# Four differences of the down weights' parts: from two in the routing stage and two in the expert phase to all four in the expert phase's first three tiles

## The diff under test

No difference is made in the routing stage. In the expert phase VectorE makes `w2[0]` and `w2[1]` in step 0, `w2[2]` in step 1 and `w2[3]` in step 2, each time after the low part of the next tile's input and ahead of the step's own multiplication. The first down product (TensorE's step 2) waits for all four.

```diff
-SPLIT_EARLY = 2
...
             dve.wait_ge(hi_done, len(w2))
-            for w in w2[0:SPLIT_EARLY]:
-                nc.vector.tensor_tensor(w[:, :, D:2 * D], w[:, :, D:2 * D].bitcast(F32), w[:, :, 0:D].bitcast(F32), ALU.subtract)
...
             def down(i, e):
                 if i.fixed and i.n == 0:
-                    pe.wait_ge(w2_split, FB - SPLIT_EARLY)
+                    pe.wait_ge(w2_split, FB)
...
             def step(i):
                 if (i + 1).exists():
                     low_h(i + 1)
-                if i.fixed and i.n < FB - SPLIT_EARLY:
-                    split_w2(w2[SPLIT_EARLY + i.n])
+                if i.fixed and i.n < FB - 1:
+                    for fb in (0, 1) if i.n == 0 else (i.n + 1,):
+                        split_w2(w2[fb])
                 multiply(i)
```

## What the kernel has to compute

```python
x = x + ga * attention(layernorm(x) * (1 + ca) + sa)
h = layernorm(x) * (1 + cb) + sb
weights, selected = phi_routing(h @ gate_w.T)          # two experts per token
for e in range(8):
    a = silu(h @ w1[e].T) * (h @ w3[e].T)
    out = out + wte[:, e:e+1] * (a @ w2[e].T)          # w2: the down weights
x = x + gb * out
```

## Where the time went without the edit

| | before |
|---|---|
| median of 3 | 639.5 us |
| lowest, highest | 638.82, 640.78 us |
| profiled execution | 639.21 us, span 637.3 us |
| PE busy | 552.9 us (87%) |
| DVE busy | 486.4 us (76%) |
| ACT busy | 397.1 us (62%) |
| POOL busy | 309.7 us (49%) |
| TensorE clock, mean granted | 0.960 |

### Profiler output for the unedited kernel

One profiled execution on the slowest core, in us unless ns is written; L12 is line 12 of the kernel. 1 busy time (PEld: TensorE's weight loads), 2 busy tenths in 40 slices (PEclk: granted clock), 3 DMA queues, 4 the chain that ended last, 5 costly groups with the idle time before them and its releaser, 6 DMA issues. The chain is left out here.

```text
span 637.3 us, 15145 instructions
## 1 busy us (share of the span) xinstructions
PE 552.9 (87%) x4019; PEld 354.9 (56%) x4063; DVE 486.4 (76%) x1532; ACT 397.1 (62%) x742; POOL 309.7 (49%) x532
## 2 busy tenths in 40 slices
PE   5685899999999898999998877899999999999910
PEld 3452444443444344444433744788888888888810
DVE  8997988988888888888863887887666666666627
ACT  3671677767777676766677787455555555555534
POOL 3000634656656474534455001666777777667310
PEclk9985999999999999999999989999999999999965
DMA  7284386434333442313212640111111111111159
GB/s 215 89 265 143 122 268 198 150 101 139 116 119 115 132 135 80 117 52 120 84 56 70 164 132 10 39 47 46 43 50 45 41 45 49 42 45 48 33 153 255
DMA packets 69656, 66.48 MB, mean 104 GB/s; under 512 B 9176, under 2 KB 58856, under 8 KB 69592
## 3 DMA queue, kind: packets, MB, share of 16 engines
q1 hardware_dynamic: 64320, 55.86, 28.6%
q0 software_dynamic: 4576, 9.38, 5.2%
q10 hardware_dynamic: 712, 0.66, 0.3%
HBM read 35.55 MB, written 30.18 MB: 103 GB/s over the span
## 5 line engine op out<-in xcount | busy, mean ns | idle before, releaser
L550 DVE CUSTOM_DVE_ANT_0 b_unused<-b_max_ps,above 128x512 bf16<-128x512 f32 (+2 forms) x384 | 182.1, 510 | 28.7 <-PE b_max_ps L608 18.9
L725 ACT ACTIVATE b_probs<-b_ab_ps 128x1024 f32<-128x1024 f32 x128 | 130.5, 1021 | 64.7 <-PE b_ab_ps L632 64.4
L772 POOL TENSOR_SCALAR_AFFINE_SELECT b_probs<-b_probs 128x256 f32<-128x256 f32 (+1 forms) x320 | 106.7, 361 | 110.1 <-ACT b_probs L725 102.1
L608 PE MATMUL b_max_ps<-k_own,q_pack 128*128 128x384 bf16 (+3 forms) x493 | 119.2, 306 | 15.9 <-DVE b_row_max L550 8.7
L608 PEld LDWEIGHTS b_max_ps<-k_own,q_pack 128*128 128x128 bf16 x512 | 42.7, 98 | 107.2 <-DVE b_row_max L550 83.5
L662 PE MATMUL b_o_ps<-b_probs,v_aug 128*32 128x512 f32 (+3 forms) x1024 | 94.8, 444 | 1.3 <-POOL b_probs L772 0.8
L1351 POOL DMA_INDIRECT y_rows<-d_y,dst x71 | 70.2, 989 | 47.2 <-DVE d_y L1527 40.4
L1513 DVE TENSOR_TENSOR d_g<-d_silu,d_ps 128x512 f32<-128x512 f32 x71 | 48.8, 688 | 42.3 <-ACT d_silu L1458 26.2
L1345 POOL DMA_INDIRECT h_ring<-h_rows,src x70 | 68.9, 984 | 22.6 <-issue 18.3
L632 PE MATMUL b_ab_ps<-q_pack,k_own 128*128 128x128 bf16 (+2 forms) x360 | 71.2, 303 | 7.2 <-DVE b_row_max L550 5.0
L1464 ACT ACTIVATE d_g_hi<-d_ps 128x512 fp32r<-128x512 f32 x71 | 42.5, 598 | 39.5 <-PE d_ps L1396 39.5
(11 more groups left out here) (229 smaller groups left out, 991.5 us busy)
## 6 DMA issues: line engine op xcount, KB each, us to landing
sums<-out_T SPq DMA_DIRECT2D x32, 256.0 KB, 2.1
q_pack<-q_rows SPq DMA_DIRECT2D x64, 98.0 KB
k_rows<-pieces SPq DMA_DIRECT2D x24, 256.0 KB, 3.1
q_rows<-pieces SPq DMA_DIRECT2D x24, 256.0 KB, 3.2
k_own<-k_rows SPq DMA_DIRECT2D x64, 96.0 KB
b_raw<-in_w_T SPq DMA_DIRECT2D x16, 256.0 KB, 3.7
scratch<-sums SPq DMA_DIRECT2D x9, 256.0 KB, 3.4
x<-in_x SPq DMA_DIRECT2D x4, 512.0 KB, 4.7
```

The source lines that it names most:

```text
L550: last = nc.vector.tensor_tensor_reduce(unused[:, at, c:c + n], max_ps[at][:, c:c + n], above[:, L - n:L], 1.0, -LOWEST, ALU.add, ALU.max, ...
L608: last = nc.tensor.matmul(bank[:, c:c + 128 * (i + 1)], q_pack[:, gv, j // 2, i * 128:(i + 1) * 128], k_own[:, gv, j, 0:128 * (i + 1)], st ...
L725: nc.scalar.activation(probs[:, g % 2, j // 2, 1024 * (j % 2):1024 * (j % 2 + 1)], ab_ps[:, 1024 * (j % 2):1024 * (j % 2 + 1)], ACT.Exp, s ...
L772: nc.gpsimd.affine_select(out=p, in_=p, pattern=pattern, compare_op=ALU.is_ge, fill=0.0, base=0, channel_multiplier=-1).then_inc(masked, 1)
```

## Forecast, written ahead of the run

VectorE was taken to bound the routing stage's end and the first three tiles, TensorE the rest from tile 0's down product. The sum 2.55 - 1.44 = +1.1 us gave 640.3 us, range 638.6 to 642.2.

## Timing with the edit

Run time stayed within half a per cent, up by 0.4%.

| | before | after |
|---|---|---|
| median | 639.33 us (12 executions, 638.37 to 640.78) | 641.81 us (12 executions, 640.61 to 643.2) |
| ratio | | 1.004, 95% interval 1.0029 to 1.005 |
| profiled execution | 639.21 us, span 637.3 us | 642.64 us, span 640.7 us |
| PE busy | 552.9 us | 556.1 us |
| DVE busy | 486.4 us | 486.4 us |

The changed kernel is 2.48 us slower (641.81 - 639.33). VectorE does the same work in the same busy time.

A forecast was written before the change was run, and what follows sets the result against it.

The forecast's parts named there:

- its cost: Expert phase, tiles 0 and 2: one more difference each on VectorE (1.22 us) starts the first down product 2.55 us later.
- its gain: End of the routing stage: without VectorE's two differences ScalarE ends last and the expert phase starts 1.44 us earlier.
- its likeliest verdict: Whole kernel: time within 0.3% of the kernel before, chance 0.70; slower by over 0.3% had 0.24, faster 0.06.
- such a delay stays to the end: From tile 0's down product on TensorE is the bound, so the 2.55 us shift stays to the end.
- The hope: Between the stages: a gap of about 1.0 us may keep the clock up, up to 1.7 us earlier, 1 us surviving.
- The fear: Ahead of the first down product: a new TensorE wait of some 2 us lowers the clock, 1.7 us more, about 642.2 us.

## Review

### Why the prediction was right in its cost and wrong in its gain

**The outcome and its main cause.** The kernel went from 639.33 to 641.81 us, 2.48 us slower. The forecast was 640.3 us with a range of 638.6 to 642.2 us; the range held the time, but its likeliest verdict, no change beyond 0.3%, did not come: the ratio is 1.004 (1.0029 to 1.005). The main cause is that the two moved differences of 1.22 us each now stand in VectorE's queue in tiles 0 and 2, where TensorE waits for VectorE, and delay the first down product by 2.58 us; and that leaving the routing stage gave back almost nothing. With both placed ahead of the first low part of h (the remainder of a tile's input), where VectorE waits anyway, the kernel took 639.04 us, ratio 0.9993 to the kernel before.

**The cost was sized rightly.** The prediction added two differences to VectorE's chain and put the first down product 2.55 us later on the phase's own clock. (Its own working, 407.10 + 1.22 + 1.22 = 409.54 against 406.93, gives 2.61 us.) Two traces at the full clock, one with the two differences left out and one with all four made in the tiles and TensorE's pause filled with idle products, show 2.58 us: 1.14 us from tile 0 and 1.44 us from tile 2. The second difference in tile 0 alone cost 1.23 us in the medians. The tile-2 difference costs more than its own 1.22 us because the first down product used to start 0.12 us after the start of the low part of h for tile 3, without waiting for it, and now starts only behind the difference that follows this low part. The prediction also said that such a delay stays to the end, and it does: from the second down product to the last takes 197.9 to 198.2 us in all eight profiles.

**The gain was the step that failed.** The prediction read that VectorE finished last in the routing stage, that the next to finish was ScalarE 1.44 us earlier, and took these 1.44 us as gained. It counted only what engines do. The first gather, the transfer that fetches the tokens of tile 0, had been issued at 392.29 in that stage and landed at 394.98, 0.26 us before VectorE's end. The stage ends when this has landed too. In the changed kernel the gather lands at 394.54 and the phase starts at 394.87, 1.51 us after ScalarE's end. With the gather issued in the next phase instead, the phase started 0.28 us after ScalarE's end. So the differences had been nearly free where they were: with them left out entirely the kernel took 638.97 us, ratio 0.9998 (0.9987 to 1.0008). The corrected sum is 2.58 - 0.2 = 2.4 us, against 2.48 measured.

**The clock came out on the bad side in the profiled execution.** The prediction named two ways. The hope was that a shorter pause between the stages, 1.0 us, would keep the clock up; the pause stayed at 2.25 us because the boundary stayed. The fear was that the new pause ahead of the first down product would lower the clock at a price of 1.7 us. In the profiled execution it did: TensorE waited 1.69 us, the granted clock was 0.50 (the 1.2 GHz level) in the next 3.3 us, and the second down product followed after 4.45 us instead of 2.88 us, 1.57 us lost. The Trainium skill, page "TensorE: Matmul & The Clock Gate", Part 1, says that the throttled state is the default and that activity releases it. This trace agrees, with 0.50 behind the stretch in which TensorE was busy for 1.22 of 2.90 us, and 0.99 in the stretch after that, once it had worked without a pause. But the pause does not always cost this: with the first gather issued one phase later TensorE waited the same 1.69 us, the clock stayed at 1.00, and the second down product followed after 2.89 us.

The clock varies from execution to execution in the kernel before as well (25 executions: mean clock 0.954 to 0.970, 638.21 to 641.16 us). Taken at a mean clock of 0.965 or more, the changed kernel's six executions have a median of 641.06 us and seven of the kernel before 638.77 us, 2.3 us apart. At 0.961 or less it is six with 642.52 us and 14 with 640.0 us, 2.5 us apart. So the loss is about the same at either clock, near the 2.4 us that the delay on VectorE explains, and a low mean clock is not more frequent after the change than before it (six of 12, 14 of 25). With the pause filled by idle products the kernel took 641.41 us, and no execution passed 642, where half of the changed kernel's did. This is 0.4 us less than the changed kernel's median, and the two ratios' intervals overlap (1.0017 to 1.0044 and 1.0029 to 1.005), so a share of the clock in the median is not shown.

**That the range held the time is in part luck.** Its upper end, 642.2 us, was there for a fall of the clock (640.3 + 1.7 is 642.0). The median came near it for another reason, the 1.2 us of gain that did not come.

**What stays open.** With the difference in tile 2 as the only extra one the kernel took 642.81 us, 4.0 us more than the kernel before. Its profile shows three losses: the delay of 1.44 us, 1.4 us of lowered clock behind the same pause (1.68 us), and 1.0 us of lowered clock in tile 0, where the first multiplication waited for TensorE's products at 0.50. In the whole change the clock was as low in tile 0, but there the second difference on VectorE took that time anyway. This is one reason why the two halves measured alone (1.23 and 4.0 us) add up to twice the whole. Every one of the six executions had a mean clock of 0.963 or less; why the clock fell more often there than in the whole change was not settled.

### What to carry to other kernels

The end of a stage that all engines leave together can be set by a transfer in flight, as by the gather here: before a removed instruction at its end is counted as a gain, add the landing time to the issue of every DMA in the stage, and take the smaller gap. Work that must move into the start of a pipeline belongs where its engine waits for the first data (here 2.4 us ahead of the first low part cost nothing that the time shows), and not between the steps of the first tiles (the same work cost 2.5 us). A new pause on TensorE is to be priced twice, by its length and by what the clock may do behind it. One profile does not tell which of the two it will be: the same 1.69 us lowered the clock in one profile and not in another.

### What the runs showed of the hardware

The phase began 0.33 us after the landing of the first gather in each of the six profiles with the gather inside the stage and no difference behind it (landing and start: 394.54 and 394.87 in the changed kernel, 395.20 and 395.53 with the differences left out, 395.07 and 395.40 with them ahead of the first low part). The landing came 2.58 to 2.73 us after the issue, and GpSimd had been done with issuing after 1.14 us. The Trainium skill, page "DMA: Bandwidth & Descriptors", section "Anatomy of one DMA — SWDGE (gpsimd) path", puts the time of a transfer issued by GpSimd at about 2 us plus its bytes over the bandwidth, and most of the 2 us down to the confirmation of the last write. By the fit on that page of the Trainium skill the 64 KB of this gather (128 rows of 512 bytes) would take, as an estimate, 2.15 us. The traces show some 0.5 us more, and no run here shows how the time divides.

The issue of a gather took GpSimd 1.46 us while VectorE made two differences beside it, and 0.95 us in the kernel with these differences left out.

The warming products, the eight idle products at the phase's start, took 1.89 us in four profiles (full clock) and 2.62 to 3.36 us in four others, behind pauses of 1.02 to 2.30 us and 2.15 to 2.45 us. With nearly the same pause the clock fell in one execution and not in another.
